# Second attention: the probabilities are divided by their sums before they are turned, on VectorE, instead of after the product with the values

## The edit

The exponentials of a tile, 128 tokens by 4 heads by 77 context rows, are summed over the 77 by VectorE, and the reciprocals of the sums multiply them in place (`probabilities`). Only then are they turned, so the turn waits for `pn1_ok` instead of `exp1_ok`. The product with ones, its memory and `normalise1` are gone; ScalarE copies the product with the values out of PSUM (`heads_copy`). Several steps move to another `k`, and in VectorE's list `norm_apply(2, p)` goes ahead of `residual1(r)`. The `keep_clock` calls of the tail are as before. Declarations are left out of the diff.

```diff
@@ -417,6 +416,12 @@
                 if q:
                     act.wait_ge(pv1_ok, q)
                 copy(PT1[:, :, t * P:(t + 1) * P], PS[0:KC, NAT1[q][t], :].rearrange("p (h n) -> p h n", h=H1)).then_inc(pt1_ok, 1)
+
+            def heads_copy(q):
+                act.wait_ge(pv1_ok, q + 1)
+                if q:
+                    act.wait_ge(proj1_ps, q)
+                copy(OnT1, PS[:, PV1[q], 0:SQ]).then_inc(ont1_ok, 1)
 
             def low_rank_exp(q):
                 act.wait_ge(d_ok, q + 1)
@@ -454,17 +459,20 @@
                     if k == 13 and m < NQ - 1:
                         exp1(m - 1, 0, TQ)
                 if m >= 2:
-                    if k == 0:
+                    if k == 1:
                         turned_copy(m - 2, 0)
                         turned_copy(m - 2, 1)
+                    if k == 4:
+                        heads_copy(m - 2)
                     if k == 7:
                         zt_copy(3, m - 2)
-                if m >= 3 and k == 1:
+                if m >= 3 and k == 0:
                     gated_down_copy(m - 3)
             exp1(2, 0, TQ)
             gated_down_copy(1)
             turned_copy(2, 0)
             turned_copy(2, 1)
+            heads_copy(2)
             zt_copy(2, 3)
             q1_high(3)
             exp1(3, 0, 1)
@@ -472,6 +480,7 @@
             zt_copy(3, 2)
             turned_copy(3, 0)
             turned_copy(3, 1)
+            heads_copy(3)
             low_rank_exp(2)
             zt_copy(3, 3)
             gated_down_copy(2)
@@ -759,12 +768,13 @@
                 nc.vector.tensor_tensor(Pn1[:, t, :].rearrange("p (i k) -> p i k", i=H1), got,
                                         most.unsqueeze(2).broadcast_to([P, H1, KC]), ALU.subtract).then_inc(sub1_ok, 1)
 
-            def normalise1(q):
-                dve.wait_ge(pv1_ok, q + 1)
-                if q:
-                    dve.wait_ge(proj1_ps, q)
-                link(nc.vector.reciprocal(rs1, PS[:, PV1[q], SQ:2 * SQ]))
-                nc.vector.tensor_tensor(OnT1, PS[:, PV1[q], 0:SQ], rs1, ALU.mult).then_inc(ont1_ok, 1)
+            def probabilities(q, t, n):
+                dve.wait_ge(exp1_ok, TQ * q + t + n)
+                rows = Pn1[:, t:t + n, :].rearrange("p t (i k) -> p t i k", i=H1)
+                share = sum1[:, t:t + n, :]
+                link(nc.vector.reduce_sum(share, rows, AX.X))
+                link(nc.vector.reciprocal(share, share))
+                nc.vector.tensor_tensor(rows, rows, share.unsqueeze(3).broadcast_to([P, n, H1, KC]), ALU.mult).then_inc(pn1_ok, n)
 
             def residual1(q):
                 dve.wait_ge(proj1_ps, q + 1)
@@ -866,15 +876,15 @@
             gated(11)
             weigh(2)
             gated(12)
+            probabilities(0, 0, TQ)
             gated(13)
             gated(14)
-            normalise1(0)
             for m in range(2, NQ):
                 p, r = m - 1, m - 2
                 gated(E * m - 1)
                 norm_stats(2, p)
+                norm_apply(2, p)
                 residual1(r)
-                norm_apply(2, p)
                 norm_stats(3, r)
                 gated(E * m)
                 norm_apply(3, r)
@@ -890,24 +900,26 @@
                 margins(r)
                 gated(E * m + 4)
                 choose_one(r)
+                if p < 2:
+                    probabilities(p, 0, TQ)
                 gated(E * m + 5)
                 gated(E * m + 6)
                 finish(r)
-                if p < 2:
-                    normalise1(p)
+                if p == 2:
+                    probabilities(p, 0, TQ)
             gated(E * NQ - 1)
             norm_stats(2, 3)
             norm_apply(2, 3)
-            normalise1(2)
             rotate(3)
             residual1(2)
             q1_low(3)
             norm_stats(3, 2)
             subtract_max(3, 0)
             subtract_max(3, 1)
+            probabilities(3, 0, 1)
+            probabilities(3, 1, 1)
             norm_apply(3, 2)
             project(2)
-            normalise1(3)
             match(2)
             residual1(3)
             norm_stats(3, 3)
@@ -1218,7 +1230,7 @@
 
             def turn(q, t):
 
-                pe.wait_ge(exp1_ok, TQ * q + t + 1)
+                pe.wait_ge(pn1_ok, TQ * q + t + 1)
                 for h in range(H1):
                     last = nc.tensor.transpose(PS[0:KC, NAT1[q][t], h * P:(h + 1) * P], Pn1[:, t, h * KC:(h + 1) * KC], ident)
                 last.then_inc(tr1_ps, 1)
@@ -1226,10 +1238,8 @@
             def values1(q):
 
                 pe.wait_ge(pt1_ok, TQ * (q + 1))
-                for column in range(2):
-                    for h in range(H1):
-                        last = nc.tensor.matmul(PS[HD1 * h:HD1 * (h + 1), PV1[q], column * SQ:(column + 1) * SQ], (V1[:, q // 2, :], ones1[:, :])[column], PT1[:, h, :],
-                                                start=True, stop=True)
+                for h in range(H1):
+                    last = nc.tensor.matmul(PS[HD1 * h:HD1 * (h + 1), PV1[q], 0:SQ], V1[:, q // 2, :], PT1[:, h, :], start=True, stop=True)
                 last.then_inc(pv1_ok, 1)
 
             def out1_proj(q):
@@ -1309,13 +1319,14 @@
                         q1_proj(m - 1)
                     if k == 7:
                         nat1(m - 1)
-                    if k == 12 and m < 3 or k == 13 and m == 3:
-                        turn(m - 1, 0)
-                        turn(m - 1, 1)
-                    if k == 14 and m < 3:
-                        values1(m - 1)
+                    if k == 13 and m < 3 or k == 15:
+                        if k == 13 or m == 3:
+                            turn(m - 1, 0)
+                            turn(m - 1, 1)
+                        else:
+                            values1(m - 1)
                 if m >= 2:
-                    if k == 0:
+                    if k == 1:
                         out1_proj(m - 2)
                     if k == 3:
                         transposes(3, m - 2)
@@ -1323,7 +1334,7 @@
                         projections(m - 2)
                     if k == 11:
                         gated_down_rows(m - 2)
-                    if k == 13:
+                    if k == 14:
                         last_product(m - 2)
             values1(2)
             pe.wait_ge(y_used, NQ * E - 2)
```

More of the change, by code:

```diff
@@ L97, in fused_layers @@
         PTs = sb("PTs", [P, UH, 2, S]); PT = PTs[0:BK, :, :, :]
-        V2 = sb("V2", [BK, B, NB, G0, VS]); ones1 = sb("ones1", [KC, HD1])
+        V2 = sb("V2", [BK, B, NB, G0, VS])
         Zhi = sb("Zhi", [P, B * S], f32r); Zlo = sb("Zlo", [P, B * S], f32r)
@@ L114, in fused_layers @@
         fill = sb("fill", [1, B, H1 * KC], f32r); onesf = sb("onesf", [1, P]); onesr = sb("onesr", [1, P], f32r)
-        mx1 = sb("mx1", [P, TILES, H1])
+        mx1 = sb("mx1", [P, TILES, H1]); sum1 = sb("sum1", [P, TQ, H1])
         Q1hi, Q1lo = Zhi, Zlo
@@ L119, in fused_layers @@
         PT1 = flat[0:KC, 0:H1 * SQ].rearrange("p (h n) -> p h n", h=H1)
-        OnT1, rs1, gdT = flat[:, 4 * SQ:5 * SQ], flat[:, 5 * SQ:6 * SQ], flat[0:RSUM, 6 * SQ:7 * SQ]
+        OnT1, gdT = flat[:, 4 * SQ:5 * SQ], flat[0:RSUM, 6 * SQ:7 * SQ]
         pj = sb("pj", [P, TILES, PROJ]); dn = sb("dn", [P, TILES, RSUM])
@@ L153, in fused_layers @@
         q1_ps = sem("q1_ps"); q1_rot = sem("q1_rot"); q1_hi = sem("q1_hi"); q1_ok = sem("q1_ok")
-        nat1_ps = sem("nat1_ps"); sub1_ok = sem("sub1_ok"); exp1_ok = sem("exp1_ok")
+        nat1_ps = sem("nat1_ps"); sub1_ok = sem("sub1_ok"); exp1_ok = sem("exp1_ok"); pn1_ok = sem("pn1_ok")
         tr1_ps = sem("tr1_ps"); pt1_ok = sem("pt1_ok"); pv1_ok = sem("pv1_ok")
@@ L260, in _ @@
             nc.gpsimd.memset(euler[:, :, :], EULER)
-            link(nc.gpsimd.memset(ones1[:, :], 1.0))
             nc.gpsimd.memset(mcat[:, :, :, :].bitcast(fp32), 0.0).then_inc(consts, 1)
```

## The computation

```python
def _L1_xattn_ref(x, mem_seq, mem_mask, rms_scale, q_w, kv_w, out_w):
    ...
    logits = jnp.einsum('BTKGH,BSKH->BKGTS', q, k, preferred_element_type=jnp.float32)
    masked = jnp.where(mem_mask[:, None, None, None, :], logits, MASK_FILL)
    probs = jax.nn.softmax(masked, axis=-1).astype(x.dtype)
    enc = jnp.einsum('BKGTS,BSKH->BTKGH', probs, v).reshape(B, T, NUM_HEADS, HEAD_DIM)
    return jnp.einsum('BTNH,NHD->BTD', enc, out_w)
...
    x = x + _L0_ffn_ref(_layernorm(x, axis=-1), ...)
    x = x + _L1_xattn_ref(_layernorm(x, axis=-1), ctx_1024, ctx_1024, mask_BxS2_bk0, ...)
    x = x + _L1_ffn_ref(_layernorm(x, axis=-1), ...)
```

## The kernel as it stood

| | us |
|---|---|
| median of 3 timed runs (range) | 216.76 (216.54 to 216.82) |
| profiled execution, its own time | 216.55 |
| span of the profiled execution | 214.7 |
| TensorE busy in the span | 202.3 (94%) |
| VectorE busy | 133.7 (62%) |
| ScalarE busy | 88.4 (41%) |

### Profiler output for the unedited kernel

How to read it: one execution, slowest core, us unless ns; L and a number is a source line. 1 busy time by engine, 2 the same in 40 slices (tenths; PEclk the granted TensorE clock), 3 DMA queues, 4 the chain that set the end, 5 groups by cost and what they waited for, 6 DMA issues and landing times.

```text
span 214.7 us, 3857 instructions
## 1 busy us (share of the span) xinstructions
PE 202.3 (94%) x1463; PEld 165.7 (77%) x1463; DVE 133.7 (62%) x422; ACT 88.4 (41%) x149; POOL 52.0 (24%) x57
## 2 busy tenths in 40 slices
PE   7989999969999999999989999998999998999983
PEld 5736553335799999999988999887899897766762
DVE  2698768396988878635612816821563671585883
ACT  2275666574334434433383343284234237014010
POOL 2235995007942007400000111110020130101110
PEclk9999999999999999999999999999999999999999
DMA  6996033000000000000000000000000000000001
GB/s 187 383 382 252 2 95 103 0 0 3 0 3 2 0 3 3 0 3 0 3 0 0 3 0 0 3 2 0 27 0 2 3 0 0 27 0 0 2 0 49
DMA packets 4988, 8.27 MB, mean 39 GB/s; under 512 B 413, under 2 KB 3178, under 8 KB 4714
## 3 DMA queue, kind: packets, MB, share of 16 engines
q1 hardware_dynamic: 4394, 7.33, 9.7%
q10 hardware_dynamic: 576, 0.71, 1.2%
HBM read 7.51 MB, written 0.52 MB: 37 GB/s over the span
## 4 chain that ended last, share of the span: by engine, by line
PE 61%; DVE 6%; ACT 5%; issue 3%; POOL 1%; ACTq 0%; POOLq 0%; DVEq 0%
PE PS L1191 24%; PE PS L1176 7%; PE PS L1177 7%; PE PS L1180 7%; DVE PTs L766 2%; PE PS L1270 2%; ACT L413 2%; PE PS L1223 2%; PE PS L1231 1%; PE PS L947 1%; PE PS L1217 1%; PE PS L1202 1%; ACT Pn L413 1%; PE PS L1265 1%; PE PS L1039 1%
## 5 line engine op out<-in xcount | busy, mean ns | idle before, releaser
L396 ACT ACTIVATE H<-PS 128x512 f32<-128x512 f32 x64 | 38.0, 597 | 74.7 <-PE PS L1180 74.4
L1191 PE MATMUL PS<-W2s,H 128*128 128x128 f32 x512 | 68.4, 277 | 0.0
L1191 PEld LDWEIGHTS PS<-W2s,H 128*128 128x128 f32 x512 | 62.5, 192 | 1.7 <-ACT H L396 0.8
L1176 PE MATMUL PS<-Zhi,W1hi 128*128 128x256 f32 x128 | 41.2, 322 | 1.0 <-ACT H L396 1.0
L1180 PE MATMUL PS<-Zlo,W1hi 128*128 128x256 f32 x128 | 36.0, 282 | 0.0
L1177 PE MATMUL PS<-Zhi,W1lo 128*128 128x256 f32 x128 | 36.0, 281 | 0.0
L235 POOL TENSOR_TENSOR rstd<-ve,mhalf 128x2 f32<-128x2 f32 x12 | 8.4, 698 | 98.4 <-DVE ve L499 98.4
L737 DVE SCALAR_TENSOR_TENSOR X<-PS,gate,X 128x128 f32<-128x128 f32 x64 | 19.4, 344 | 15.6 <-PE PS L1191 15.3
L1176 PEld LDWEIGHTS PS<-Zhi,W1hi 128*128 128x128 f32 x128 | 24.4, 191 | 2.2 <-issue 2.2
L1177 PEld LDWEIGHTS PS<-Zhi,W1lo 128*128 128x128 f32 x128 | 24.4, 190 | 0.0
L1180 PEld LDWEIGHTS PS<-Zlo,W1hi 128*128 128x128 f32 x128 | 24.1, 188 | 0.0
(11 more groups left out here) (166 smaller groups left out, 300.6 us busy)
## 6 DMA issues: line engine op xcount, KB each, us to landing
Wst<-up SPq DMA_DIRECT2D x8, 256.0 KB, 5.9
W2s<-down SPq DMA_DIRECT2D x2, 1024.0 KB, 11.5
C1s<-c SPq DMA_DIRECT2D x1, 749.0 KB, 7.8
W1s<-w SPq DMA_DIRECT2D x1, 581.0 KB, 9.1
X<-x SPq DMA_DIRECT2D x2, 256.0 KB, 4.6
out<-X SPq DMA_DIRECT2D x4, 128.0 KB, 1.8
C0s<-c ACTq DMA_DIRECT2D x1, 356.0 KB, 6.5
ctx<-ctx SPq DMA_DIRECT2D x1, 308.0 KB, 6.7
```

Of the source, the lines that this page charges most:

```text
L396: nc.scalar.activation(H[:, u % NH, :], PS[:, u % 2, :], ACT.Silu).then_inc(silu_ok, 1)
L1176: nc.tensor.matmul(to, hi, Zhi[:, columns_of(q)], start=(i == 0), stop=False)
L1191: last = nc.tensor.matmul(PS[:, 2 + n % NY, t * P:(t + 1) * P], H[:, u % NH, i * SQ + t * P:i * SQ + (t + 1) * P], W2s[:, e, 2 * pair + i, :],
```

## Timing with the edit

Slower: a run takes 1.3% more time than it did.

| | before | after |
|---|---|---|
| median of 4 runs (range), us | 216.65 (216.22 to 216.82) | 219.53 (218.81 to 220.29) |
| ratio, 95% interval | | 1.0134 (1.0107 to 1.0161) |
| profiled execution, its own time, us | 216.55 | 219.19 |
| span of the profiled execution, us | 214.7 | 217.4 |
| mean granted TensorE clock, profiled execution | 1.000 | 0.984 |

The change makes the kernel 1.3% slower, outside the range that was forecast. Ratios leave out the executions that were most disturbed; medians and ranges in this text are over all executions. The four runs after line up: the run with the highest mean clock was the shortest, that with the lowest the longest.

The account below looks back on a forecast made before the run. TensorE was taken to set the time until the last unit, then the order of dependent steps and the dummies between them. Tail 2.3 us more, dense part 1.9 less: 0.4 slower, 217.2 us, between 216.1 and 218.2.

Parts of the forecast that it names:

- The dense part: Up to the last unit, where TensorE is dense: what leaves its list counts in full, 1.9 us less.
- the two products with ones: Quarters 0 and 1, in TensorE's dense list: their removal saves 0.5 us each, 1.0 in all.
- a wait of 0.9 us for a copy: Last product of quarter 0 waiting for its copy: goes, as copy moves one unit ahead and product one back; 0.9 us.
- The tail at full clock: After the last unit, up to the output projection: dependent steps and dummies make it 2.3 us later.
- the last scores 0.55 us late: Tail: quarter 2's turn follows the last unit and waits for VectorE; slack leaves the last scores about 0.55 us late.
- 2.4 us of norming on VectorE: Tail: VectorE norms two tiles, 1.2 us each, ahead of the normed rows that TensorE's turned rows wait for.
- the ten dummies ... take 2.25: Ahead of the last output projection: dummies start at 200.9 us and take 2.25, so the projection waits until 203.1.
- the sum: Whole kernel: 2.3 us more in the tail less 1.9 us in the dense stretch, 0.4 us slower.

## Review

### Why the prediction was wrong

**The main cause: TensorE's clock.** The change lets TensorE stand idle in the tail. In the third quarter's attention it waits 1.27 us for VectorE's sums and products and 0.73 for ScalarE's copy of the turned rows; in the last quarter's it waits 1.05 us for VectorE's sums and products and 0.96 for the rows that VectorE norms behind them. After the last of these its granted clock fell from 1.00 to 0.50 (the two levels, 2.4 and 1.2 GHz) and stayed there for 6.8 us, from 197.0 to 203.8. With all four stretches filled with dummy products, and all of VectorE's work in place, the clock stayed at 0.996 or above in ten executions and the time was 216.98 us instead of 219.53: level with the kernel before (ratio 1.0011, 0.9993 to 1.0029). The converse holds too: taking twelve dummies out of the kernel before, so that TensorE stood idle in the same part of the tail, brought its clock down and its time from 216.67 to 218.99 us. Of the 5.0 us that the tail lost up to the last output projection, the half clock took 2.5; the other 2.5, the new order at full clock, the dense part's gain of 2.1 nearly paid for.

The Trainium skill ("TensorE: Matmul & The Clock Gate", "Part 1: The HAM clock gate") has it that "the default state is throttled, and activity releases the throttle". On the release the trace agrees: the granted clock reads 1.00 or 0.50, with a value in between only where a window takes in a change, and it fell after TensorE had stood idle and came back after 6.8 us in which TensorE was busy. Of the default state the clock reading shows nothing: in the kernel before it stands at 1.00 from the start of the span. But the first fourteen dummies there, of 128 x 512 too, take 0.42 us each (1.45 to 7.37 us), near the 0.44 us of the half clock, and four more of them later on 0.27 (24.65 to 25.72 us).

**The dense part was right.** The prediction took 1.9 us off: 0.5 us for each of the two products with ones that stand in TensorE's dense list, and a wait of 0.9 us for a copy. Measured: 2.07 us less from 70 us on to unit 60, the fourth-last of the 64 feed-forward units. TensorE is busy 1.12 us less there, for sixteen products, and idle 0.95 less, and the wait is not in the trace any more.

**The tail at full clock was nearly right.** The prediction added 2.3 us: the last scores 0.55 us late, 2.4 us of norming on VectorE ahead of the normed rows that TensorE's list has next, and then ten dummies in front of an output projection that was already free to start. Measured with the clock kept up, 2.5 us (25.79 instead of 23.28 us from unit 60 to that projection); most of the 0.2 us between is that the ten dummies take 2.43 us at full clock, and not 2.25. Counted from unit 60, the normed rows came 2.93 us later than before (20.92 against 17.99 us), where the prediction had 0.55 and 2.4, which is 2.95. With four of the ten dummies the kernel took 1.2 us less (215.78 against 216.98), and the way from unit 60 to the projection was 1.38 us shorter: more than half of that delay was dummies in front of work that was ready. So at full clock gain and loss nearly cancel: 216.98 against 216.69 us of the kernel before, 0.3 us more, where the sum had 0.4.

**The step that failed** is "the ten dummies ... take 2.25". They took 4.4 us, 199.06 to 203.49 us in the timeline (2.4 with the clock kept up), and the products just ahead of them were slower as well (the product with the values 1.08 us instead of 0.64). Between the kernels with the stretches open and filled, the dummies make 2.0 of the 2.5 us, and the products between the normed rows and them 0.5 (2.97 against 2.44 us). The duration was read where the clock was full and carried into a place in front of which the same prediction had put 2.4 us of VectorE's work for TensorE to wait for. That the idle stretches would change the price of what comes behind them was not asked.

**Where the clock falls is not fixed.** In the profiled execution of the changed kernel it fell behind the last quarter's stretches. With those two filled alone, it fell behind the third quarter's, from 184.6 to 188.0 us, and the time was 219.27 us. With the last quarter done as before the change and the third the new way, four executions of ten kept a clock of 0.998 or more and took 215.31 to 215.85 us, and six with 0.980 to 0.992 took 216.05 to 217.98. In two profiled executions the third quarter's two stretches left the clock at 1.00, and in two others the same two brought it down. What decides between executions of one program was not settled. The changed kernel's spread, 218.81 to 220.29 us, with the clock highest in the shortest run and lowest in the longest, fits this.

### What to carry to other kernels

When work moves from TensorE to another engine in a stretch of dependent steps, add up the idle time that TensorE gets there, and price everything behind it at half clock as well as at full; read the granted clock by stretches before any other cause is looked for. Dummy products that keep the clock belong into the waits themselves: after the order of the work has changed, those that stood in the old waits hold up work that is ready, and the new waits are empty. A fill of one idle stretch can leave the time as it was because the next one takes its place, so a test of this kind fills them all.

### What the runs showed that was not expected

Short idle stretches were enough. In the kernel before with twelve dummies taken out, one of 1.36 us stood ahead of the fall, with 1.9 us of short products behind it; in the changed kernel the last two ahead of it were of 1.05 and 0.96 us. They do not bring the fall each time: the kernel before waits 0.71 and 0.77 us behind 179 us at a clock of 1.00 throughout, and 1.27 and 0.73 us in the third quarter brought it down in some executions and not in others. The Trainium skill ("TensorE: Matmul & The Clock Gate", "HAM oscillation — how this bites in real kernels") warns of a clock that falls in idle gaps between bursts of products. The runs agree with the fall; the gaps that it describes are longer than any here, and on their length the runs decide.

Each of the dummies, 128 x 512, took 0.24 us at the full clock and 0.44 at the half (ten in 2.43 us with all stretches filled, in 4.43 us in the changed kernel). They are there to keep the clock; where it had fallen they cost nearly twice as much, and it came back at 203.8 us, 0.3 us behind the last of the ten.
